# Channel totals on TensorE, packing in f16, four 64x64 products for the unpaired tap row, and a new order of work in a binary-convolution and wavelet-attention kernel

## The diff under test

The channel totals come from seven products of the pixels with a matrix `ones` of two columns, written beside the transposes and copied by the same ScalarE pass; VectorE keeps the maximum only. ScalarE multiplies one image's signs by PACK in f16, and VectorE adds two f16 operands; pk moves by one element, so that its inner columns begin at an even one. Both edges are written in one pass. The row-2 taps are products of 64 rows by 64 columns, the second tile's on partitions 64 to 127. The loops are written out with a new order for every engine, GpSimd takes the last identity too, and the weights of row 2 stand in both halves.

```diff
-CENTRE_FIRST = (1, 0, 2, 3, 5, 4)
+UPPER_ROWS = (1, 0, 2)
+LAST_ROW = (3, 5, 4)
-        pk = sb("pk", [P, 2, HH * RS], F16)
+        pkbuf = sb("pkbuf", [P, 2, HH * RS + 2], F16)
+        pk = pkbuf[:, :, 1:HH * RS + 1]
+        ones = sb("ones", [P, 2])
-        spt = sb("spt", [GP, NG, P])
+        spt = sb("spt", [GP, NG * P + NI])
+        pixels = spt[:, 0:NG * P].rearrange("p (g c) -> p g c", c=P)
+        pixel_sums = spt[:, NG * P:NG * P + NI]
...
+        def edges(ap, step):
+            part, rows, cols = ap.ap
+            return bass.AP(ap.tensor, ap.offset, [part, rows, [step, 2], cols])
...
 SyncE
-            for p in range(PAIRS + 4):
-                column_shifts(p, 2)
-                store(p - 4, 0)
-                column_shifts(p, 1)
-                row_shifts(p, 1)
-                row_shifts(p, 2)
-                store(p - 4, 1)
-                upper(p, 1)
-                upper(p, 2)
...
-                    load(p + 2)
-                base_plane(p + 1)
+            for p in range(4, PAIRS - 1):
+                upper(p - 1, 2)
+                load(p + 1)
+                base_plane(p)
+                store(p - 4, 0)
+                store(p - 4, 1)
+                column_shifts(p, 1)
+                column_shifts(p, 2)
+                row_shifts(p, 1)
+                row_shifts(p, 2)
+                upper(p, 1)
...
 ScalarE
+            def weight_signs(pair):
+                act.wait_ge(s_sgn, 3 * pair + 1)
+                nc.scalar.activation(sgn[:, 1, :], sgn[:, 1, :], ACT.Copy, scale=PACK).then_inc(s_sgn, 1)
+            for p in range(2, PAIRS - 2):
+                bands(p - 2, 1)
+                keep_pixels(p - 1)
+                negative(p, 0)
+                bands(p - 2, 2)
+                bands(p - 2, 3)
+                quotients(p + 1, 0)
+                spatial_map(p - 1)
+                negative(p, 1)
+                quotients(p + 1, 1)
+                signs(p + 2, 0)
+                signs(p + 2, 1)
+                channel_sums(p - 1)
+                weight_signs(p + 2)
+                hidden(p - 1)
+                quotients(p + 1, 2)
+                quotients(p + 1, 3)
+                channel_map(p - 1)
+                fuse(p)
+                quotients(p + 1, 4)
+                bands(p - 1, 0)
+                quotients(p + 1, 5)
...
 VectorE
-                for to, of, n in ((X0, 0, W), (0, W - HALO, HALO), (X0 + W, 0, HALO)):
-                    nc.vector.scalar_tensor_tensor(out=dst[:, :, to:to + n], in0=src[:, 1, :, of:of + n], scalar=PACK,
-                                                   in1=src[:, 0, :, of:of + n], op0=ALU.mult, op1=ALU.add).then_inc(s_pk, 1)
+                nc.vector.tensor_tensor(dst[:, :, X0:X0 + W], src[:, 1, :, :], src[:, 0, :, :], ALU.add).then_inc(s_pk, 1)
+            def pack_edges(pair):
+                nc.vector.tensor_tensor(edges(dst[:, :, 0:HALO], X0 + W), edges(src[:, 1, :, W - HALO:W], HALO - W),
+                                        edges(src[:, 0, :, W - HALO:W], HALO - W), ALU.add).then_inc(s_pk, 1)
-                for c in range(2):
-                    nc.vector.tensor_reduce(spin[:, c, :], spt[:, :, :].rearrange("p g (i c) -> p (g i) c", c=C),
-                                            AX.X, (ALU.add, ALU.max)[c]).then_inc((s_sum, s_mx)[c], 1)
+                nc.vector.tensor_reduce(spin[:, :], pixels.rearrange("p g (i c) -> p (g i) c", c=C), AX.X, ALU.max) \
+                  .then_inc(s_mx, 1)
+            for p in range(3, PAIRS - 1):
+                first_stage(p - 3, 1, 0)
                 weight_pixels(p - 2)
+                first_stage(p - 3, 1, 1)
                 prelu(p - 1, 1)
                 second_stage(p - 3, 0, 0)
                 second_stage(p - 3, 0, 1)
+                add_a(p, 0)
                 channel_maxima(p - 2)
-                add_a(p, 0)
                 add_a(p, 1)
                 second_stage(p - 3, 1, 0)
-                add_b(p, 0)
                 pack(p + 1)
                 second_stage(p - 3, 1, 1)
+                pack_edges(p + 1)
                 add_a(p, 2)
                 add_a(p, 3)
+                add_b(p, 0)
+                add_b(p, 1)
+                add_b(p, 2)
+                add_a(p, 4)
                 over_channels(p - 1)
-                add_b(p, 1)
-                add_a(p, 4)
-                add_b(p, 2)
                 add_a(p, 5)
-                first_stage(p - 2, 0)
                 prelu(p, 0)
...
 TensorE
-                for t in (j % DUOS * 2, j % DUOS * 2 + 1):
-                    for k in CENTRE_FIRST:
+                for t in pair_of_tiles:
+                    for k in UPPER_ROWS:
                         for f in range(2):
+                            tap(t, k, f, slice(0, P), 0, k == UPPER_ROWS[0], False)
+                for k in LAST_ROW:
+                    for h, t in enumerate(pair_of_tiles):
+                        for f in range(2):
+                            one = tap(t, k, f, slice(h * C, (h + 1) * C), 2 - h, False, k == LAST_ROW[-1])
...
+                for g in range(NG):
+                    one = nc.tensor.matmul(lb[0:GP, FAR + 1, NG % 4 * P + 2 * g:NG % 4 * P + 2 * g + 2], px[:, g * GP:(g + 1) * GP],
+                                            ones[:, :], start=True, stop=True)
...
+            for p in range(2, PAIRS):
                 conv(p, 0)
+                spatial(p - 2)
                 conv(p, 1)
                 correct(p, 0)
                 back(p - 2)
                 correct(p, 1)
                 fusion(p - 1)
+                conv(p, 2)
                 hidden_layer(p - 2)
-                conv(p, 2)
+                conv(p, 3)
+                correct(p, 2)
                 channel_layer(p - 2)
-                conv(p, 3)
+                correct(p, 3)
+                conv(p, 4)
                 project(p - 2, 0)
-                correct(p, 2)
+                conv(p, 5)
+                project(p - 2, 1)
                 transposes(p - 1)
-                correct(p, 3)
-                project(p - 2, 1)
-                conv(p, 4)
-                conv(p, 5)
                 correct(p, 4)
+                correct(p, 5)
                 project(p - 2, 2)
                 project(p - 2, 3)
-                correct(p, 5)
-                spatial(p - 1)
```

More of the change, by code:

```diff
@@ L235, in load @@
                 k = pair % SLOTS
+                if pair == SLOTS - 1:
+                    sp.wait_ge(s_set, 6)
                 if pair >= SLOTS:
@@ L250, in base_plane @@
                 pp = pair % 2
-                sp.wait_ge(s_pk, 3 * pair + 3)
+                sp.wait_ge(s_pk, 2 * pair + 2)
                 if pair >= 2:
@@ L321, in _ @@
             load(1)
-            for p in range(PAIRS + 4):
+            column_shifts(0, 1)
+            column_shifts(0, 2)
+            row_shifts(0, 1)
+            row_shifts(0, 2)
+            upper(0, 1)
+            upper(0, 2)
+            sp.dma_start(toep[:, :, :], band7).then_inc(s_toep, 16)
+            load(2)
+            base_plane(1)
+            column_shifts(1, 1)
+            column_shifts(1, 2)
+            row_shifts(1, 1)
+            row_shifts(1, 2)
+            upper(1, 1)
@@ new lines, in _ @@
+            upper(1, 2)
+            load(3)
+            base_plane(2)
+            column_shifts(2, 1)
+            column_shifts(2, 2)
+            row_shifts(2, 1)
+            row_shifts(2, 2)
+            upper(2, 1)
+            upper(2, 2)
+            load(4)
+            base_plane(3)
+            column_shifts(3, 1)
+            column_shifts(3, 2)
+            row_shifts(3, 1)
+            row_shifts(3, 2)
+            upper(3, 1)
+            for p in range(4, PAIRS - 1):
[5 more added lines that the diff above has]
+                column_shifts(p, 1)
@@ L338, in _ @@
-                base_plane(p + 1)
+            upper(PAIRS - 2, 2)
+            base_plane(PAIRS - 1)
+            store(PAIRS - 5, 0)
+            store(PAIRS - 5, 1)
+            column_shifts(PAIRS - 1, 1)
+            column_shifts(PAIRS - 1, 2)
+            row_shifts(PAIRS - 1, 1)
+            row_shifts(PAIRS - 1, 2)
+            upper(PAIRS - 1, 1)
+            upper(PAIRS - 1, 2)
+            store(PAIRS - 4, 0)
+            store(PAIRS - 4, 1)
+            store(PAIRS - 3, 0)
+            store(PAIRS - 3, 1)
@@ L360, in first_stage @@
                 rows = "p i (r w) -> p i r w"
[L361 to L364, removed]
+                to = half[:, :, j, :].rearrange("p i (r a w) -> p i r a w", a=2, w=W2)[:, :, :, k, :]
+                nc.gpsimd.tensor_tensor(to, band[:, :, 2 * j, :].rearrange(rows, w=W2),
+                                        band[:, :, 2 * j + 1, :].rearrange(rows, w=W2),
+                                        (ALU.add, ALU.subtract)[k]).then_inc(s_half[j], 1)
             def add_identity(l, i):
-                if i and l == PAIRS - 1:
-                    return
                 im = ORDER[i]
@@ L373, in add_identity @@
```

(165 more changed lines are left out.)

177 lines of the change are left out of this document (125 added, 52 removed).

## The computation

```python
out  = sign(x + bias0)
out1 = conv3x3(out, scale0 * sign(w0))
out2 = conv3x3(shift4(out, 1), scale1 * sign(w1))     # channel quarters rolled by 1: rows, rows, columns, columns
out3 = conv3x3(shift4(out, 3), scale2 * sign(w2))     # rolled by 3
y = prelu(bn(out1 + out2 + out3) + x + bias1) + bias2

fused   = relu(bn(conv1x1(haar_dwt(y))))               # 64 channels, 28 x 28
sp_in   = concat(mean(fused, channels), max(fused, channels))
spatial = sigmoid(conv7x7(sp_in)) * fused
ch_map  = sigmoid(mlp(mean(spatial, pixels)) + mlp(max(spatial, pixels)))
bands   = relu(bn(conv1x1(ch_map * spatial)))          # 4 x 64 channels
result  = haar_idwt(bands) + y
```

## Baseline

| what | value |
|---|---|
| median of 3 runs | 559.42 us (558.93 to 563.57) |
| time of the profiled execution | 556.87 us |
| its span | 555.1 us |
| VectorE (DVE) busy | 462.4 us, 83% |
| TensorE products (PE) busy | 428.6 us, 77% |
| ScalarE (ACT) busy | 298.3 us, 54% |
| GpSimd (POOL) busy | 210.3 us, 38% |
| DMA, packets of the main queue | 96.18 MB, 78.6% of 16 engines' span |
| mean granted TensorE clock | 0.917 of full speed |

### Its profile

How to read it: one execution, slowest core, us unless ns; L and a number is a source line. 1 busy time by engine, 2 the same in 40 slices (tenths; PEclk the granted TensorE clock), 3 DMA queues, 4 the chain that set the end, 5 groups by cost and what they waited for, 6 DMA issues and landing times. The chain is left out here.

```text
span 555.1 us, 10536 instructions
## 1 busy us (share of the span) xinstructions
PE 428.6 (77%) x4320; PEld 252.9 (46%) x4320; DVE 462.4 (83%) x423; ACT 298.3 (54%) x358; POOL 210.3 (38%) x77
## 2 busy tenths in 40 slices
PE   0448889898798959898789879896789869886440
PEld 0324455545464625565355544554455635543210
DVE  1645697999899995999699986999699978989745
ACT  4123657666466645666466636666466637373330
POOL 5000000336352724254433635254234535263753
PEclk9968999989899997999898978999899989897765
DMA  8988889777999889887989799877989767641344
GB/s 228 207 174 190 175 160 215 131 171 153 203 225 212 192 176 251 173 176 144 224 189 221 169 197 229 193 160 149 225 199 212 151 155 156 154 95 23 94 116 116
DMA packets 26832, 96.85 MB, mean 174 GB/s; under 512 B 8616, under 2 KB 9008, under 8 KB 26784
## 3 DMA queue, kind: packets, MB, share of 16 engines
q1 hardware_dynamic: 26784, 96.18, 78.6%
HBM read 27.82 MB, written 25.69 MB: 96 GB/s over the span
## 5 line engine op out<-in xcount | busy, mean ns | idle before, releaser
L775 PE MATMUL cv<-planes,wl 128*64 128x385 f16 (+1 forms) x2304 | 224.5, 350 | 57.9 <-DMA planes<-planes 32.3
L775 PEld LDWEIGHTS cv<-planes,wl 128*64 128x64 f16 x2304 | 151.1, 115 | 118.1 <-issue 36.5
L372 POOL TENSOR_TENSOR res<-res,xin 128x1568 f32<-128x1568 f32 x31 | 110.2, 3555 | 220.6 <-DVE res L711 220.6
L633 DVE SCALAR_TENSOR_TENSOR xin<-cv,scale,xin 128x784 f32<-128x784 f32 x96 | 96.7, 1025 | 51.6 <-PE cv L786 51.1
L362 POOL TENSOR_TENSOR half<-band 128x784 f32<-128x784 f32 x32 | 92.8, 2921 | 114.7 <-ACT band L418 114.7
L408 ACT ACTIVATE qb<-cv 128x784 f16<-128x784 f32 x96 | 77.3, 819 | 74.0 <-PE cv L775 73.7
L644 DVE SCALAR_TENSOR_TENSOR xin<-qb,bscale,xin 128x1568 f32<-128x1568 f16 x48 | 100.0, 2084 | 0.0
L711 DVE SCALAR_TENSOR_TENSOR res<-half,obias 128x784 f32<-128x784 f32 x64 | 76.9, 1226 | 5.2 <-DMA out<-res 5.1
L418 ACT ACTIVATE band<-lb,bias,inv 128x784 f32<-128x784 f32 x64 | 62.6, 1003 | 16.1 <-PE lb L896 15.3
L455 ACT ACTIVATE neg<-xin,nkbias 128x1568 f32<-128x1568 f32 x32 | 51.3, 1602 | 30.8 <-DVE xin L655 18.9
L655 DVE SCALAR_TENSOR_TENSOR xin<-neg,calpha,xin 128x1568 f32<-128x1568 f32 x32 | 58.9, 1841 | 3.6 <-ACT neg L455 3.6
(11 more groups left out here) (77 smaller groups left out, 255.3 us busy)
## 6 DMA issues: line engine op xcount, KB each, us to landing
out<-res SPq DMA_DIRECT2D x64, 392.0 KB, 4.8
xin<-in_x SPq DMA_DIRECT2D x30, 784.0 KB, 9.9
planes<-pk SPq DMA_DIRECT2D x64, 217.0 KB, 5.4
planes<-planes SPq DMA_DIRECT2D x32, 434.0 KB, 6.5
planes<-pk SPq DMA_DIRECT2D x128, 54.1 KB, 3.9
planes<-planes SPq DMA_DIRECT2D x32, 106.6 KB, 2.7
planes<-planes SPq DMA_DIRECT2D x32, 102.7 KB, 2.7
xin<-in_x SPq DMA_DIRECT2D x4, 392.0 KB, 6.1
```

The lines of the kernel that those rows point to most:

```text
L372: nc.gpsimd.tensor_tensor(res[:, im, :], res[:, im, :], xin[:, l % SLOTS, im, :], ALU.add) \
L633: nc.vector.scalar_tensor_tensor(out=duo_rows(p, j).rearrange("p (a b) -> p a b", b=TN), in0=cv[:, t:t + 2, 0:TN], scalar=scale[:, v:v + 1 ...
L775: one = nc.tensor.matmul(cv[f * C:(f + 1) * C, t, 0:TN].rearrange("p (r w) -> p r w", w=W)[:, :, a:b], wl[:, v, k, :], pl[:, row:row + TR, ...
```

## Timing with the edit

Faster: a run takes 6.2% less time than it did.

The changed kernel took 525.37 us (median of 4 runs, 523.23 to 528.64) beside 559.2 us for the kernel before in the same comparison: a ratio of 0.938, 95% interval 0.931 to 0.946.

What follows compares the result with a forecast made beforehand. VectorE was taken to set the pace in the middle, a pair costing about 30 us on average; 559 - 34 (VectorE's work) - 6 (gaps) + 2 (end) = 521 us, range 497 to 549.

Steps and rivals of the forecast that it cites:

- 34 us off VectorE, and off the time: VectorE, each pair: one spin reduction (1.07 us) and about half the packing go, 2.1 us a pair, 34 us over 16 pairs.
- TensorE was not the limit, so its saving counts nothing: TensorE's conv: 64x64 products side by side save 56 of 224.5 us, 112 small products come; nothing counted toward the time.
- The gaps of 32 us stay but for 6 us: Conv's 32.3 us of waits for copied planes: mostly unchanged, 6 us gained with pack ahead of add_b.
- Both stores now stand ahead of the column shifts: Planes' copies: both stores precede the column shifts, with DMA engines already 0.87 to 0.92 busy; gaps taken as mostly unchanged.
- 2 us lost at the end: Kernel's end: the last identity on GpSimd costs 2 us.
- The strongest way to the other side: Planes' copies, delayed by stores: every pair waits over 4 us, VectorE's saving becomes waiting, 568 us; slower by over 1%: 0.10.

## Review

### Why the prediction was right in its time, and where its steps missed

The forecast was 521 us (497 to 549) and the kernel took 525.4 us. That the time came so close is in part luck: the sum took 34 us off for less work on VectorE and 6 us for waits, while over eleven pairs in the middle about 11 us came from shorter pairs without a gap and 23 us from waits that went, and the errors cancelled.

The main cause of the outcome: VectorE and TensorE were both close to the length of a pair and waited for each other and for the planes, and with all three parts of the change a pair fell from 30.7 to 27.6 us, as work leaves both engines and the waits are put under other work. VectorE's cuts alone took the kernel from 557.6 to 553.9 us; the new order alone to 547.2 us. Leaving one part out of the changed kernel gave 550.4 us without the new order, 543.9 us without the 64x64 products and 539.4 us without VectorE's cuts. Against 525.4 us each part, put in last, is thus worth 14 to 25 us by the medians (17 to 28 us by the ratios to the kernel before). The order is the largest: with the same cuts and products in the old order, VectorE waited 30.4 us for TensorE's corrections between 140 and 430 us, and 8.8 us in the new order.

- "34 us off VectorE, and off the time". The work did go: one reduction a pair (33.1 to 17.2 us) and 43% of the packing (34.4 to 19.7 us), 31 us by the rows. The step that failed is to count it in full on the path. The cuts alone were worth 3.7 us in the old order, as the totals' 1.47 us of products landed right ahead of a correction that VectorE waits for. Even in the changed kernel the shortest pairs are only 1.0 us shorter (28.0 to 27.0 us), beside 1.9 us less work. Some add_b and prelu begin inside a pass of GpSimd and wait until it ends; such waits took 1.2 us more in the pair of 27.0 us than in that of 28.0 us, against 0.3 us less idle time: one add_b there took 3.26 us and one prelu 2.37 us, instead of 1.84 us. The forecast had no term for this.
- "TensorE was not the limit, so its saving counts nothing". This step failed. It was busy 26.5 of 30 us in the window that the forecast read, and the cuts add products to it. Without the 64x64 products the changed kernel took 543.9 us, 18 us more; and with the totals' products made twice there, 1.45 us a pair, 561.0 us. The size of the saving was off too: conv's products fell by 40 us, not 56.
- "The gaps of 32 us stay but for 6 us". The step is mis-sized: over eleven pairs what a pair costs above the shortest ones fell from 2.7 to 0.6 us, 23 us in all. The 32 us were TensorE's waits for the planes, while VectorE waited 51.1 us for TensorE's corrections. A wait of TensorE also costs more than its length: behind the wait of 3.87 us in the kernel before, 24 products took 3.65 us instead of 2.21 us, at a mean granted clock of 0.57 between 268 and 272 us (1.00 between 239 and 242 us):

```profile
268.02 3.65 PE L775 MATMUL cv<-planes,wl 128*64 128x392 f16 x24 [3.87 <-DMA planes<-planes]
```

- "Both stores now stand ahead of the column shifts". The forecast feared for the planes' copies, and of the first column shifts it was right: they were issued 8.6 us after the start of the packing (at 237.91 and 229.34 us), where in the kernel before it was 5.0 us (245.80 and 240.85 us). But the upper copies, the last of the chain, were issued 20.6 us after it in both kernels, and they landed in 4.3 us, where before, with a store issued just ahead of them, it took 6.5 us. From the start of the packing to the convolution that needs the shifted plane it was thus 27.2 us before (240.85 to 268.02 us) and 24.6 us after (229.34 to 253.94 us). With SyncE's whole old order alone put back, the copies took 6.5 us again, the kernel took 543.8 us and TensorE waited 4.4 us for planes in one pair of its timeline. The place of the stores is the likely reason; moving them alone was not tried.
- "2 us lost at the end". It was 6.5 us. VectorE stood still while TensorE made the last pair's transposes and totals at a slower clock:

```profile
472.82 4.58 DVE L869 SCALAR_TENSOR_TENSOR res<-half,obias 128x784 f32<-128x784 f32 x2
486.18 1.09 DVE L827 TENSOR_REDUCE spin<-spt 112x14 f32<-112x896 f32 x1 [8.78 <-ACT spt L506]
```

This is VectorE's timeline of the changed kernel near its end: 8.8 us ahead of the last maximum. The new order alone does not bring the loss: with the old work and the old products in it, the end took 56.3 us, beside 55.3 us before and 61.8 us after. With SyncE's old order put back into the changed kernel it took 57.6 us, and the last transposes ran at full speed (0.98 us). How the loss divides stays open.
- The strongest way to the other side, 568 us by a slower chain of planes' copies, did not come, and its price was not worked out from rows; but a mere part of the old order in the changed kernel did bring such times: 571.2 us with TensorE's corrections put behind projection and totals, 585.3 us with add_b split up again. The forecast did not see that the order alone decides over tens of microseconds.

### What to carry to other kernels

When two engines are each busy some 90% of a step, work moved from one to the other can gain little until the receiver is relieved too and the moved work is put where nobody waits for its end: here the same cuts were worth 3.7 us alone and at least 14 us as the last of three. Ask of each added instruction what stands behind it in its queue and who waits for that. And price a new order by the waits it closes, with one run that keeps the new work in the old order. When an instruction takes longer than its like, look at what the neighbouring engine was doing as it began, one instruction at a time: a mean over three hid that one waited and two did not.

### What the runs showed of the hardware

- Four 64x64 products on different halves of rows and columns do run side by side, at least in part: a call of 24, half of them such, took 1.83 us against 2.21 us for 24 of 128 rows: 17% less, where full overlap would give 25% by the estimate that the second half of the call takes half its time. The Trainium skill, "TensorEngine Tiling (Array Packing)", section "Tiling Modes", says that different tiles can load and multiply in parallel; by that rule, the trace agrees, with the shorter call. What the rest of the time is, no run here tells.
- add_b and prelu have both tensor inputs in SBUF. Away from GpSimd's passes they took 1.84 us. In the eleven traces 162 took over 1.88 us; each had begun inside a pass of GpSimd and ended 1.65 us behind its end (within 0.01 us), so it had waited the pass out. Another 65 began inside a pass and took no longer: 31 of them in the last 0.22 us of it, and 34 in its first 0.23 us, and these 34 kept GpSimd waiting instead, as its pass ended 1.7 us behind theirs. Of the 96 add_a of the changed kernel, which read PSUM, 65 began inside a pass of GpSimd, and none took longer for it (1.0 us). The same holds where add_b is first: GpSimd's pass of 265.68 us, begun just after the start of an add_b, took 3.50 us and ended 1.73 us behind the end of that add_b; the like pass behind it took 1.86 us.
- Two long waits of TensorE were each followed by a slower stretch. The 24 products behind a wait of 3.87 us in the kernel before took 3.65 us instead of 2.21 us, with a mean granted clock of 0.57 between 268 and 272 us, near the lower level of 1.2 GHz; behind a wait of 4.44 us, in the changed kernel with SyncE's old order, they took 3.20 us instead of 1.83 us, at 0.53.
- Between 470 and 500 us of the changed kernel the granted clock was 0.61 in the mean, so mostly at 1.2 GHz; in the 30 us ahead of it TensorE had been busy 22.5 us at 0.97, mostly 2.4 GHz. The same seven transposes took 1.74 us instead of 0.97 us and the totals 2.63 us instead of 1.45 us:

```profile
458.22 0.97 PE L1042 MATMUL lb<-ident,fused 128*112 128x128 f32 x7
459.03 1.45 PE L1045 MATMUL lb<-ones,fused 128*112 128x2 f32 x14
...
480.95 1.74 PE L1042 MATMUL lb<-ident,fused 128*112 128x128 f32 x7
482.49 2.63 PE L1045 MATMUL lb<-ones,fused 128*112 128x2 f32 x14
```

This is TensorE's timeline of the last two pairs.
